# New orders on four engines, the choice of two experts in two pieces, and gate products of 1024 columns

## The chip, the cores and the metric

The kernel runs on one core of a Trainium2 chip. The metric is the device time of one execution in microseconds; the time of the kernel before is 1452.87 us, the median of three runs (1452.71 to 1453.18).

## The reference, cut to what matters

The input x is 8 x 64 x 128 x 64 (batch, rows, width, channels). Four layers follow one another, each added to its input and each with a layer norm over the 64 channels ahead of it:

```
x = x + conv_scan(ln(x), W0)        # row h = ln(x)[h] + relu(conv9(row h-1)), row after row
x = x + moe_top2(ln(x))             # 8 experts 64x64, softmax over a router, the best two of each token
x = x + conv_scan(ln(x), W1)
x = x + moe_by_expert(ln(x))        # 32 experts, each takes its best 8 of 8192 tokens of a batch
```

In `moe_top2` a token's output is the sum over its two chosen experts of share times (x times the expert's matrix, plus its bias). The convolution is a recurrence over the 64 rows: a row needs the finished row above it.

## The kernel before, in words

Rows are taken in pairs, so there are 32 pairs of 128 x 1024 (two rows of 8 batches). One iteration `t` of an unrolled loop of 38 works on seven pairs at once, each in another stage: norm 0 of pair t, convolution 0 of pair t-1, router of pair t-2, experts of pair t-3, norm 2 of pair t-4, convolution 1 of pair t-5, norm 3 and gate logits of pair t-6. A tail of some 100 us after the loop picks the best tokens and runs the last experts.

There is no scheduler. Each engine has a function `iteration` that calls the stages' pieces in the order in which the engine runs them, and semaphores tie the engines together. Each engine works strictly in that order, so a piece that waits holds all pieces behind it. The names that the text uses, with lines of the kernel before:

- PE: `conv(l, h, steps)` (L1152) is row h of a pair in convolution l, five taps of one 128x512 matmul each, in fp32 (two passes, so two records each). `turn_half` (L1126) transposes four 128x128 blocks; `carry_turn`, `ffn_turn`, `y_turn`, `dup_turn`, `hat3_turn` call it twice, `route_turn` (L1204) and `gate_turn` (L1216) are like it. `gate_spread(k)` (L1242) spreads two gates over 64 channels each, into the banks `g_ps[0]` and `g_ps[1]`, for k = 0 to 7. `expert(k)` (L1253) multiplies the gated input with two experts' matrices on half of the array's columns each. `route` (L1190) and `logit` (L1286) use small parts of the array.
- DVE: `scaled(k)` (L787) multiplies the two banks of `gate_spread(k)` with the input, giving `z_half` for `expert(k)`. `sums` and `sums_of_squares` (L734, L742) are the reductions of a norm, `inverse` (L749, L752, L755) its last three small steps. `carry_row(l, h)` (L774) finishes a convolution's row. `add_x1`, `add_x2`, `add_x3` (L792) add a layer's transposed output to its input. `choose_two` (L828 to L837) picks the best two of eight experts in 25 small instructions, `shares` (L846 to L850) makes the two shares.
- ACT copies transposes and router results out of the banks (`y_evac` L529, `dup_evac` L567, `gate_evac` L624 and others), squares (L540) and takes logarithm and exponential for a norm (`deviation`, L545 and L548).
- POOL subtracts the mean (`centre`, L416 and L424), multiplies with the inverse deviation (`scale`, L432), and makes the gates of the two experts (`gates`, L444 to L464).

All transposes share two banks, so each waits until the one before in the same bank has been read (`take_turn`). A gate spread into a bank waits until the product before has read it. The order of DVE's pieces at the end of an iteration is `scaled(7)`, `choose_two`, `shares`, `carry_row(1, 1)`; the next iteration's first transpose on PE is `carry_turn(1)`, which needs that last `carry_row`.

## Time and profile before

| what | value |
|---|---|
| median of three runs | 1452.87 us |
| the profiled execution, and its span | 1453.71 us, 1452.0 us |
| PE busy | 1275.7 us, 88% |
| DVE busy | 1155.3 us, 80% |
| POOL busy | 688.9 us, 47% |
| ACT busy | 581.7 us, 40% |
| mean granted TensorE clock | 0.959 of full speed |

The span is the time from the first to the last instruction; what lies around it is 1.7 us. PE's busy time counts matmuls whose ends are modelled and overlap, so how full PE is must be read from the distance between the starts of its instructions. In the page's 40 slices the granted clock stands at 9 tenths or more from the third slice to the 37th and falls in the tail.

### The profile page before, as it was taken

To read this page: it belongs to the slowest core of one execution; us is meant where nothing else is said; L and a number is where in the kernel's file an instruction comes from. 1 tells how busy PE (TensorE), PEld (TensorE's weight loads), DVE (VectorE), ACT (ScalarE), POOL (GpSimd) and SP (SyncE) were. 2 spreads that over 40 slices of the span, in tenths; PEclk is the share of its full clock that TensorE was granted. 3 is DMA by queue.
4 is the path that set the end of the run, shared out by engine and by line. 5 is a ranking of instruction groups with operands and counts; after the bars stand their busy time and mean duration, and the time that the engine had idled before them with its cause. 6 is when DMAs were issued, how large, how long until landed. Compare 5 with 4: busy or idle time off the path is not lost.

```text
span 1452.0 us, 19812 instructions
## 1 busy us (share of the span) xinstructions
PE 1275.7 (88%) x6474; PEld 593.5 (41%) x6474; DVE 1155.3 (80%) x2573; ACT 581.7 (40%) x1094; POOL 688.9 (47%) x675
## 2 busy tenths in 40 slices
PE   2687899999999999999999999999999999877144
PEld 1333344444444444444444444444444444333133
DVE  2467788888888888888888889898888998864664
ACT  1333344444444444444444444444544444432210
POOL 1334445545555455455455455554554544433254
PEclk9899999999999999999999999999999999999557
DMA  2000022222122222211222221222222111113710
GB/s 51 15 15 16 15 59 59 58 59 57 46 59 58 59 59 59 50 46 40 56 59 58 59 58 45 59 59 59 59 59 52 37 43 44 44 44 96 153 28 15
DMA packets 208853, 74.97 MB, mean 52 GB/s; under 512 B 138574, under 2 KB 208270, under 8 KB 208750
## 3 DMA queue, kind: packets, MB, share of 16 engines
q1 hardware_dynamic: 207469, 72.10, 20.3%
q0 software_dynamic: 1024, 1.57, 0.4%
q8 instruction: 52, 0.85, 0.3%
q14 instruction: 52, 0.42, 0.1%
q10 hardware_dynamic: 256, 0.03, 0.0%
HBM read 22.84 MB, written 50.86 MB: 51 GB/s over the span
## 4 chain that ended last, share of the span: by engine, by line
PE 28%; issue 28%; POOL 27%; DVE 12%; ACT 3%; SPq 1%; DMA 0%; POOLq 0%; DVEq 0%; ACTq 0%
PE banks L1152 11%; PE banks L1253 7%; POOL hat_tiles L432 7%; PE banks L1126 4%; POOL hat L424 4%; POOL hat_tiles L424 4%; POOL hat L432 3%; DVE z_half L787 3%; PE banks L1242 3%; ACT pair_tiles L567 2%; POOL gate_part L455 2%; POOL gate_part L461 2%; POOL gate_part L464 1%; DVE rl L818 1%; POOL ln_mean L416 1%
## 5 line engine op out<-in xcount | busy, mean ns | idle before, releaser
L1152 PE MATMUL banks<-pair_tiles,conv_w 128*128 128x512 f32 x1260 | 617.0, 598 | 9.2 <-DVE pair_tiles L774 8.0
L787 DVE TENSOR_TENSOR z_half<-banks,pair_tiles 128x512 f32<-128x512 f32 x512 | 327.7, 682 | 79.5 <-PE banks L1242 79.3
L1152 PEld LDWEIGHTS banks<-pair_tiles,conv_w 128*128 128x128 f32 x1260 | 219.1, 192 | 159.6 <-issue 123.8
L1253 PE MATMUL banks<-z_half,expert_pair_w 128*64 128x512 f32 x1024 | 249.3, 605 | 4.1 <-DVE z_half L787 4.1
L432 POOL TENSOR_TENSOR hat<-hat,ln_rstd 128x1024 f32<-128x1024 f32 x64 | 121.8, 1903 | 208.5 <-DVE ln_rstd L755 208.5
L416 POOL TENSOR_TENSOR ln_mean<-ln_sum,one_over_c 128x16 f32<-128x16 f32 x128 | 28.3, 221 | 339.3 <-DVE ln_sum L734 339.3
L742 DVE TENSOR_REDUCE ln_var<-square 128x16 f32<-128x1024 f32 x128 | 155.1, 1212 | 19.4 <-ACT square L540 19.3
L1242 PE MATMUL banks<-gate_c,spread 128*128 128x512 bf16 x512 | 157.3, 383 | 10.1 <-DVE z_half L787 9.6
L567 ACT ACTIVATE pair_tiles<-banks 64x512 f32<-64x512 f32 x256 | 151.5, 592 | 23.4 <-PE banks L1126 14.8
L432 POOL TENSOR_TENSOR hat_tiles<-hat_tiles,ln_rstd 128x1024 f32<-128x1024 f32 x64 | 121.6, 1900 | 12.2 <-DVE ln_rstd L755 12.2
L540 ACT ACTIVATE square<-hat_tiles 128x1024 f32<-128x1024 f32 x64 | 67.6, 1057 | 148.9 <-POOL hat_tiles L424 145.1
L545 ACT ACTIVATE ln_dev<-ln_var,eps 128x16 f32<-128x16 f32 x128 | 39.4, 308 | 214.2 <-DVE ln_var L742 213.4
L1253 PEld LDWEIGHTS banks<-z_half,expert_pair_w 128*64 128x64 f32 x1024 | 61.5, 136 | 154.9 <-issue 90.5
L424 POOL TENSOR_TENSOR hat_tiles<-pair_tiles,ln_mean 128x1024 f32<-128x1024 f32 x64 | 122.0, 1907 | 5.0
L1126 PE MATMUL banks<-ident,pair_tiles 128*128 128x128 f32 x768 | 107.5, 278 | 15.8 <-ACT logits L604 5.0
L1126 PEld LDWEIGHTS banks<-ident,pair_tiles 128*128 128x128 f32 x768 | 83.8, 141 | 82.6 <-issue 45.0
L734 DVE TENSOR_REDUCE ln_sum<-pair_tiles 128x16 f32<-128x1024 f32 x96 | 116.5, 1213 | 1.1
L529 ACT ACTIVATE pair_tiles<-banks 128x512 f32<-128x512 f32 x128 | 69.8, 595 | 103.9 <-PE banks L1126 103.9
L1242 PEld LDWEIGHTS banks<-gate_c,spread 128*128 128x128 bf16 x512 | 42.1, 97 | 161.8 <-issue 97.0
L774 DVE SCALAR_TENSOR_TENSOR pair_tiles<-banks,pair_tiles 128x512 f32<-128x512 f32 x126 | 86.0, 683 | 27.8 <-PE banks L1152 25.6
L792 DVE TENSOR_TENSOR pair_tiles<-banks,pair_tiles 128x512 f32<-128x512 f32 x128 | 82.4, 685 | 25.4 <-PE banks L1126 25.4
L1126 PE MATMUL banks<-ident,hat 128*128 128x128 f32 x512 | 73.0, 278 | 22.1 <-DVE rl L828 12.0
(187 smaller groups left out, 1458.0 us busy)
## 6 DMA issues: line engine op xcount, KB each, us to landing
pair_tiles<-in_x SPq DMA_DIRECT2D x32, 512.0 KB, 5.3
out_x<-x_t SPq DMA_DIRECT2D x32, 512.0 KB, 3.3
kept_rows<-x_t SPq DMA_DIRECT2D x64, 256.0 KB, 5.2
kept_rows<-hat SPq DMA_DIRECT2D x64, 256.0 KB, 3.4
pair_tiles<-in_L_ffn_weight SPq DMA_DIRECT2D x1, 2080.0 KB
conv_w<-in_L_conv_W SPq DMA_DIRECT2D x4, 80.0 KB, 2.6
bias_rest<-in_L_ffn_expert_b ACTq DMA_DIRECT2D x16, 2.0 KB
conv_w<-in_L_conv_W SPq DMA_DIRECT2D x4, 64.0 KB, 2.5
```

The lines of the kernel that those rows point to most:

```text
L424: gp.tensor_tensor(ln_out(l, n), tok(ln_source(l, n)), spread_over(ln_mean[l][:, :], C), ALU.subtract).then_inc(s_centred[l], 1)
L432: gp.tensor_tensor(ln_out(l, n), ln_out(l, n), spread_over(ln_rstd[l][:, :], C), ALU.mult).then_inc(s_hat[l], 1)
L567: nc.scalar.activation(halves(dup_c[n][p][C * copy:C * copy + C, :, :], hb), turn_ps[hb][C * p:C * p + C, :], ACT.Copy).then_inc(s_dup_c, 1)
L734: nc.vector.tensor_reduce(ln_sum[l][:, :], tok(ln_source(l, n)), AX.X, ALU.add).then_inc(s_sum[l], 1)
L742: nc.vector.tensor_reduce(ln_var[l][:, :], square[:, :, :], AX.X, ALU.add).then_inc(s_var[l], 1)
L774: nc.vector.scalar_tensor_tensor(out=carry[l][n][:, :, h, :], in0=conv_ps[l], scalar=0.0, in1=y_c[l][:, :, h, :], op0=ALU.max, op1=ALU.add ...
L787: nc.vector.tensor_tensor(z_half[(2 * k + p) % Z_BUFS][:, :], g_ps[p], halves(dup_c[n][p], k // EPAIRS), ALU.mult).then_inc(s_z, 1)
L792: nc.vector.tensor_tensor(halves(new, hb), turn_ps[hb], halves(old, hb), ALU.add).then_inc(s_new, 1)
L1126: last = turn(turn_ps[hb][:, P * i:P * i + P], tile(4 * hb + i), ident[:, :])
L1152: last = mm(conv_ps[l][:, :, lo:hi], conv_w[l][:, tap, :], src[:, :, lo + d:hi + d], start=(i == 0), stop=(i == len(SHIFTS) - 1))
L1242: mm(g_ps[p], sel, gate_c[n][:, HALF * hb:HALF * hb + HALF], start=True, stop=True).then_inc(s_g, 1)
L1253: mm(ffn_ps[hb][C * p:C * p + C, :], expert_pair_w[:, a, :], z_half[(2 * k + p) % Z_BUFS][:, :], start=False, stop=(a == EPAIRS - 1), skip ...
```

## The change

Eight calls of `scaled` in an iteration stay, but each is one instruction of 128x1024 over both banks in place of two of 128x512, and the six buffers `z_half` become three pairs. So its semaphore counts once per k: `gate_spread(k)` on both banks now waits for the whole product k-1 (before: each bank for its own half), `expert(k)` for one count, and `scaled(k)` starts when both spreads are there. `gate_spread(0)` and `gate_spread(4)` wait for their half of the gates alone, where before `ffn_bias` ahead of them waited for both. `choose_two` becomes `choose_first` (two additions of the bias and the first maximum, 12 instructions) and `choose_second` (13). Everything else that changes is the order of the calls in the four `iteration` functions.

```diff
-        z_half = [sb(f"z_half{n}", [P, HALF]) for n in range(Z_BUFS)]
+        z_pair = [sb(f"z_pair{n}", [P, 2, HALF]) for n in range(Z_BUFS)]
...
@@ scaled (DVE)
-                for p in range(2):
-                    step = 2 * G_STEPS * q + 2 * k + p
-                    dve.wait_ge(s_g, step + 1)
-                    wait(dve, s_ex, step - (Z_BUFS - 1))
-                    nc.vector.tensor_tensor(z_half[(2 * k + p) % Z_BUFS][:, :], g_ps[p], halves(dup_c[n][p], k // EPAIRS),
-                                            ALU.mult).then_inc(s_z, 1)
+                step = G_STEPS * q + k
+                dve.wait_ge(s_g, 2 * (step + 1))
+                wait(dve, s_ex, 2 * (step - (Z_BUFS - 1)))
+                hb, at = k // EPAIRS, 10 + 2 * n
+                nc.vector.tensor_tensor(z_pair[k % Z_BUFS][:, :, :], banks[:, 2:4, :],
+                                        pair_tiles[:, at:at + 2, HALF * hb:HALF * hb + HALF], ALU.mult).then_inc(s_z, 1)
@@ gate_spread (PE)
+                if a == 0:
+                    pe.wait_ge(s_gate_c, 2 * q + hb + 1)
                 for p in range(2):
...
-                    step = 2 * G_STEPS * q + 2 * k + p
-                    wait(pe, s_z, step - 1)
+                    wait(pe, s_z, G_STEPS * q + k)
@@ iteration (DVE), its end
-                scaled(7, t, par)
-                choose_two(t, par)
-                shares(t, par)
-                carry_row(1, 1, L_CONV1, t, par)
+                choose_first(t, par)
+                scaled(6, t, par)
+                choose_second(t, par)
+                scaled(7, t, par)
+                carry_row(1, 1, L_CONV1, t, par)
+                carry_row(0, 1, L_CONV0, t, par)
+                shares(t, par)
+                inverse(2, t, par)
@@ iteration (POOL), its end
-                scale(2, t, par)
-                gates(t, par)
+                gates(t, par)
+                scale(2, t, par)
```

On PE the experts 2 to 7 are the first place that the prediction speaks of (L1253 and L1256 are `expert`, L1242 and L1245 `gate_spread`, L1190 and L1192 `route`, L1286 and L1289 `logit`, L1152 and L1154 `conv`). Before:

```order
L1253 MATMUL banks<-z_half,expert_pair_w 64x512 x4
L1242 MATMUL banks<-gate_c,spread 128x512 x2
L1190 MATMUL banks<-pair_tiles,router_sb 32x256 x8
L1152 MATMUL banks<-pair_tiles,conv_w 128x8x62
L1242 MATMUL banks<-gate_c,spread 128x512 x2
L1204 MATMUL banks<-ident,pair_tiles 128x128 x4
L1152 MATMUL banks<-pair_tiles,conv_w 128x8x63
L1126 MATMUL banks<-ident,hat 128x128 x8
L1152 MATMUL banks<-pair_tiles,conv_w 128x8x63
L1152 MATMUL banks<-pair_tiles,conv_w 128x8x62
L1253 MATMUL banks<-z_half,expert_pair_w 64x512 x4
L1286 MATMUL banks<-pair_tiles,gate_bd 32x256 x8
```

Spreads, the router and convolution stand between the groups of two experts (x4). The same place on PE now, from the experts 2 to 4 to the end of the iteration:

```order
L1256 MATMUL banks<-z_pair,expert_pair_w 64x512 x6
L1192 MATMUL banks<-pair_tiles,router_sb 32x256 x8
L1245 MATMUL banks<-gate_c,spread 128x512 x2
L1154 MATMUL banks<-pair_tiles,conv_w 128x8x63
L1206 MATMUL banks<-ident,pair_tiles 128x128 x4
...
L1128 MATMUL banks<-ident,hat 128x128 x8
L1154 MATMUL banks<-pair_tiles,conv_w 128x8x62
L1154 MATMUL banks<-pair_tiles,conv_w 128x8x63
L1154 MATMUL banks<-pair_tiles,conv_w 128x8x62
L1245 MATMUL banks<-gate_c,spread 128x512 x2
L1289 MATMUL banks<-pair_tiles,gate_bd 32x256 x8
L1256 MATMUL banks<-z_pair,expert_pair_w 64x512 x6
```

The experts stand in three groups (2, 3 and 3) where there were four of 2; the router's matmuls stand right behind the second group and the logits' right ahead of the third.

On DVE the second place is the end of an iteration (L787 and L780 are `scaled`, L828 and L822 the start of the choice, L774 and L767 `carry_row`). Before, with the choice's middle cut:

```order
L787 TENSOR_TENSOR z_half<-banks,pair_tiles 128x512 x2
L734 TENSOR_REDUCE ln_sum<-pair_tiles 128x16
L787 TENSOR_TENSOR z_half<-banks,pair_tiles 128x512 x2
L828 TENSOR_TENSOR rl<-banks,router_bias 128x64 x2
L817 TENSOR_REDUCE rs<-rl 128x8 x2
L818 TENSOR_TENSOR rl<-rl,rs 128x64 x2
...
L837 TENSOR_TENSOR rs<-rs 128x16
L846 TENSOR_SCALAR rs<-rs 128x16
L848 RECIPROCAL rs<-rs 128x16
L850 TENSOR_TENSOR rs<-rs 128x16
L774 SCALAR_TENSOR_TENSOR pair_tiles<-banks,pair_tiles 128x8x64
```

The whole choice and the shares stand between the last product and the last `carry_row`. The same place on DVE now:

```order
L780 TENSOR_TENSOR z_pair<-banks,pair_tiles 128x1024
L822 TENSOR_TENSOR rl<-banks,router_bias 128x64 x2
...
L780 TENSOR_TENSOR z_pair<-banks,pair_tiles 128x1024
L829 SCALAR_TENSOR_TENSOR rl<-rl 128x64 x2
...
L832 TENSOR_TENSOR rs<-rs 128x16
L780 TENSOR_TENSOR z_pair<-banks,pair_tiles 128x1024
L767 SCALAR_TENSOR_TENSOR pair_tiles<-banks,pair_tiles 128x8x64 x2
L847 TENSOR_SCALAR rs<-rs 128x16
L849 RECIPROCAL rs<-rs 128x16
L851 TENSOR_TENSOR rs<-rs 128x16
L742 SCALAR_TENSOR_TENSOR ln_trial<-ln_var,ln_guess 128x16
```

The choice stands between the last three products in place of behind them, `carry_row(1, 1)` ahead of the shares, and the small steps of norm 2 (L742) right behind the shares. `sums(0)` (L734 above) has moved ahead of `scaled(4)`.

## Rows read from the trace of the kernel before

**Rows 1.** Stretches: length, busy of PE, PEld, DVE, ACT, POOL, clock, DMA.

```profile
730.60:769.60 39.00, 38.29 (x191) 17.57 (x190) 34.95 (x76) 17.33 (x33) 20.17 (x19) 1.00 0.22 55
30.00:75.20 45.20, 29.03 (x92) 14.03 (x91) 18.66 (x51) 11.26 (x21) 14.41 (x16) 0.84 0.06 16
```

**Rows 2.** Line L1216 in two windows: ns min/median/max, first and last start.

```profile
L1216 PE MATMUL banks<-ident_bf,gate_part x8: 218/219/230, 183.9 to 184.4; 128*128 128x128 bf16 x8
...
L1216 PE MATMUL banks<-ident_bf,gate_part x8: 218/219/229, 1201.9 to 1202.4; 128*128 128x128 bf16 x8
```

**Rows 3.** PE in order of time, 700 to 709: start us, us.

```profile
700.67 1.84 PE L1152 MATMUL banks<-pair_tiles,conv_w 128*128 128x504 f32 x4
702.35 0.59 PE L1242 MATMUL banks<-gate_c,spread 128*128 128x512 bf16 x2
702.78 2.70 PE L1152 MATMUL banks<-pair_tiles,conv_w 128*128 128x512 f32 x6
705.40 1.94 PE L1253 MATMUL banks<-z_half,expert_pair_w 128*64 128x512 f32 x8
707.27 0.61 PE L1242 MATMUL banks<-gate_c,spread 128*128 128x512 bf16 x2
707.72 1.04 PE L1126 MATMUL banks<-ident,hat 128*128 128x128 f32 x8
708.59 1.01 PE L1152 MATMUL banks<-pair_tiles,conv_w 128*128 128x504 f32 x2
```

**Rows 4.** PE in order of time, 713 to 737: router and waits.

```profile
714.06 0.66 PE L1190 MATMUL banks<-pair_tiles,router_sb 64*32 64x256 f32 x16
714.65 1.10 PE L1152 MATMUL banks<-pair_tiles,conv_w 128*128 128x496 f32 x2
...
717.30 0.60 PE L1126 MATMUL banks<-ident,hat 128*128 128x128 f32 x4
718.36 0.66 PE L1126 MATMUL banks<-ident,hat 128*128 128x128 f32 x4 [0.46 <-DVE rl L828]
...
723.09 1.96 PE L1152 MATMUL banks<-pair_tiles,conv_w 128*128 128x512 f32 x4
725.17 1.09 PE L1126 MATMUL banks<-ident,pair_tiles 128*128 128x128 f32 x8
...
735.24 1.01 PE L1152 MATMUL banks<-pair_tiles,conv_w 128*128 128x504 f32 x2
736.37 1.09 PE L1126 MATMUL banks<-ident,hat_tiles 128*128 128x128 f32 x8
```

**Rows 5.** All engines in order of time, 716 to 731: DVE and POOL.

```profile
716.77 1.27 DVE L787 TENSOR_TENSOR z_half<-banks,pair_tiles 128x512 f32<-128x512 f32 x2
...
717.23 1.90 POOL L424 TENSOR_TENSOR hat_tiles<-pair_tiles,ln_mean 128x1024 f32<-128x1024 f32 x1
...
718.60 2.47 DVE L818 TENSOR_TENSOR rl<-rl,rs 128x64 f32<-128x64 f32 x2
...
719.09 1.90 POOL L432 TENSOR_TENSOR hat_tiles<-hat_tiles,ln_rstd 128x1024 f32<-128x1024 f32 x1
...
722.31 0.35 DVE L818 TENSOR_TENSOR rl<-rl,rs 128x64 f32<-128x64 f32 x2
...
724.43 0.69 DVE L774 SCALAR_TENSOR_TENSOR pair_tiles<-banks,pair_tiles 128x512 f32<-128x512 f32 x1
724.58 0.41 POOL L444 TENSOR_TENSOR rl<-rl,rs 128x128 f32<-128x128 f32 x1 [3.58 <-DVE rs L850]
...
725.42 1.00 POOL L455 TENSOR_TENSOR gate_part<-rl 128x384 bf16<-128x384 f32 x1
...
730.93 1.22 DVE L734 TENSOR_REDUCE ln_sum<-pair_tiles 128x16 f32<-128x1024 f32 x1
```

**Rows 6.** ACT in order of time, at 708.

```profile
708.41 4.91 ACT L567 ACTIVATE pair_tiles<-banks 64x512 f32<-64x512 f32 x8
```

**Rows 7.** DVE in order of time, in the tail.

```profile
1380.95 9.63 DVE L1053 TENSOR_SCALAR logits<-banks,sel_id 128x1024 bf16<-128x1024 f32 x8
```

More of the change, by code:

```diff
@@ L33 @@
 G_STEPS = 2 * EPAIRS
-Z_BUFS = 6
+Z_BUFS = 3
 PARTS = 3
@@ L311, in all_iterations @@
                 iteration(t, t % 2)
-        def squares_before(l, t):
-            at = SQUARE_ORDER.index(l)
-            for back in range(1, len(SQUARE_ORDER) * DEPTH):
-                other, earlier = SQUARE_ORDER[(at - back) % 4], -((at - back) // 4)
-                q = t - (LN_LAG[other] + earlier)
-                if runs(q):
-                    return other, q
-            return None, None
         def ln_source(l, n):
@@ L535, in squares @@
                 act.wait_ge(s_centred[l], q + 1)
-                other, last = squares_before(l, t)
-                if other is not None:
+                if previous[0] is not None:
+                    other, last = previous[0]
                     act.wait_ge(s_var[other], last + 1)
+                previous[0] = (l, q)
                 nc.scalar.activation(square[:, :, :], ln_out(l, n), ACT.Square, scale=C ** -0.5
@@ L832, in choose_two @@
-                dve.wait_ge(s_route_sb, 2 * (q + 1))
-                first_max(lg, rs[0], first)
-                step(lambda a: v.scalar_tensor_tensor(out=lg2[:, a, :], in0=first[:, a, :], scalar=-BIG, in1=lg[:, a, :],
-                                                      op0=ALU.mult, op1=ALU.add))
-                first_max(lg2, rs[1], second)
-                v.tensor_tensor(rs[4][:, :], rs[1][:, :], rs[0][:, :], ALU.subtract).then_inc(s_diff, 1)
+                if part == 0:
+                    dve.wait_ge(s_route, q + 1)
+                    wait(dve, s_gate_part, q)
+                    by_column = turn_ps[1].rearrange("p (f x c e) -> p x c f e", f=2, x=2, c=4)
+                    for hb in range(2):
+                        v.tensor_tensor(lg[:, half[hb], :].rearrange("p (i f) e -> p i f e", f=2),
+                                        by_column[:, hb, :, :, 0:N_E],
+                                        router_bias[:, :].unsqueeze(1).unsqueeze(1).to_broadcast([P, 4, 2, N_E]), ALU.add
+                                        ).then_inc(s_route_sb, 1)
+                    dve.wait_ge(s_route_sb, 2 * (q + 1))
+                    first_max(lg, rs[0], first)
+                else:
+                    step(lambda a: v.scalar_tensor_tensor(out=lg2[:, a, :], in0=first[:, a, :], scalar=-BIG, in1=lg[:, a, :],
+                                                          op0=ALU.mult, op1=ALU.add))
+                    first_max(lg2, rs[1], second)
+                    v.tensor_tensor(rs[4][:, :], rs[1][:, :], rs[0][:, :], ALU.subtract).then_inc(s_diff, 1)
@@ L839, in shares, with choose_first, choose_second @@
+            def choose_first(t, par):
+                choose(0, t, par)
+            def choose_second(t, par):
+                choose(1, t, par)
             def shares(t, par):
@@ L940, in iteration @@
             def iteration(t, par):
+                add_x3(t, par)
                 sums_of_squares(0, t, par)
-                add_x3(t, par)
                 add_x2(t, par)
+                sums(3, t, par)
                 add_x1(t, par)
@@ L1292, in iteration @@
             def iteration(t, par):
[L1294 to L1297 removed]
                 carry_turn(1, s_x3, t, par)
[L1299 removed]
+                conv(1, 0, (0,), t, par)
+                conv(0, 0, (0,), t, par)
                 ffn_turn(t, par)
+                conv(1, 0, (2, 1), t, par)
+                carry_turn(0, s_x1, t, par)
@@ L1325, in iteration @@
-                conv(0, 1, (4,), t, par)
-                conv(1, 1, (0,), t, par)
-                expert(4, t, par)
-                expert(5, t, par)
-                gate_spread(6, t, par)
-                route(t, par)
-                conv(1, 1, (1,), t, par)
-                gate_spread(7, t, par)
-                route_turn(t, par)
-                conv(1, 1, (2,), t, par)
-                hat3_turn(t, par)
-                conv(1, 1, (3, 4), t, par)
+                expert(4, t, par)
+                route(t, par)
@@ L1337, in iteration @@
+                gate_spread(5, t, par)
+                conv(1, 1, (3,), t, par)
+                route_turn(t, par)
+                conv(0, 1, (3,), t, par)
+                conv(1, 1, (4,), t, par)
+                gate_spread(6, t, par)
+                hat3_turn(t, par)
+                conv(0, 1, (1, 2, 4), t, par)
+                gate_spread(7, t, par)
+                logit(t, par)
+                expert(5, t, par)
                 expert(6, t, par)
                 expert(7, t, par)
-                logit(t, par)
```

88 lines of the change are left out of this document (37 added, 51 removed).

## The prediction

> **What bounds the kernel now.** I read the table of stretches first. One iteration in the middle of the loop, from the start of one gate transposes to the next, lasts 39.0 us; PE is busy 38.29 of them, DVE 34.95, POOL 20.17, ACT 17.33, at the full clock, 1.00 [rows 1]. The reader is to see that all seven stages run, that PE is the fullest engine and that DVE, second, has 4 us left. The same transposes start at 183.9 and at 1201.9 us [rows 2]: 1018.0 us, or 26 iterations of 39.15 us. So the loop's full part is 70% of the time, and 1 us of an iteration is worth 26 us.
>
> The second view is PE in order of time, by the distance between starts, since busy times of matmuls overlap. In an undisturbed piece [rows 3] four records of convolution take 702.35 - 700.67 = 1.68 us, 0.42 each; a pair of spreads 0.43; eight transposes 708.59 - 707.72 = 0.87; a group of two experts 707.27 - 705.40 = 1.87. The router's 16 records take 714.65 - 714.06 = 0.59 [rows 4], and the logits' have the same shape. PE's content per iteration is then: 40 convolution records 16.8; 4 expert groups 7.48; 7 times 8 transposes 6.09, 4 more of the router 0.44, the gates' 8 of bf16 about 0.45; 8 spreads and the bias 3.87; router and logits 1.18. That is 36.3. Each change to a part of the array and back costs extra: the six records ahead of the experts take 2.62 where six times 0.42 is 2.52 [rows 3], so 0.1 on entering (five times, as the logits follow a group directly) and about the same on leaving router and logits: 0.7. Sum 37.0. The other 2.0 us of 39.04 are waits. The rows show the larger ones [rows 4]: `hat3_turn`'s second half starts 1.06 us after its first where four transposes take 0.44, released by DVE's L828 (0.6); the first transpose of an iteration comes 725.17 - 723.09 = 2.08 after four records that take 1.68, behind `carry_row(1, 1)` which started at 724.43 and took 0.69 [rows 5] (0.4); `y_turn(0)` comes 1.13 after two records that take 0.84, behind POOL (0.3). So PE bounds, with 5% of waits, and these come from DVE and POOL being late.
>
> Third, why DVE is late: its rows beside POOL's [rows 5]. Two comparisons of the choice, L818, take 2.47 us at 718.60; the same two take 0.35 at 722.31. At 718.60 POOL runs L424 (717.23, 1.90 us) and L432 (719.09, 1.90 us), and L818 ends just behind the second. A DVE step with two inputs from SBUF waits there for POOL's step to end: 2.1 us per iteration, in front of the shares and of `carry_row(1, 1)`. The product L787 at 716.77, one input from a bank, takes its 1.27 us in the same stretch.
>
> **The change part by part.**
>
> *PE's order.* No matmul is added or removed. Three expert groups stand where four did, the router's matmuls touch one of them and the logits' another. A group of two costs 1.87 of which four passes of 512 columns, 4 x 0.427 = 1.71 by the convolution's rate, are work; so a group costs 0.16 in itself, and 0.1 to enter. One group less saves 0.26; the router without an entry of its own and without a group's return saves 0.1 to 0.2. Together 0.4 (bounds 0.2 and 0.6). PE's content falls from 37.0 to 36.6.
>
> *Gate products.* Two L787 together take 1.27 to their end [rows 5]. No product of 1024 columns is in the trace; the nearest row is L1053 in the tail, which reads the same two banks and 1024 columns: eight take 9.63, 1.20 each [rows 7]. The other neighbour, a reduction of 1024 columns, takes 1.22 [rows 5]. So a product costs 1.13 to 1.28, the same as the pair within 0.1; I take 1.2 and no gain on DVE from it (at most 8 x 0.1). What is new is a wait: `gate_spread(k+1)` stands at the head of PE's queue until the whole product k is done, with convolution, transposes and experts behind it. From the end of one spread to the next PE has, in the new order, by the durations above: 3.4, 2.2, 2.0, 3.4, 3.4, 3.0 and 3.4 us of other work for k = 0 to 6. The product needs some 0.2 to start after the spread and 1.2 to 1.28. It is covered each time, tightest by 0.5 at k = 2; without cover a wait costs at most 1.5.
>
> *DVE and POOL.* Laid end to end from the first transposes (0), PE comes to the gates' transposes at 7.7, spread 0 at 9.0, `y_turn(0)` at 13.6, experts 0 and 1 at 15.8, `dup_turn` at 18.2, experts 2 to 4 and the router at 22.0 to 25.4, `route_turn` at 26.8, spreads 6 and 7 at 28.9 and 32.7, experts 5 to 7 at 33.8 to 36.5. `choose_first` follows at 27.4. POOL's last long step before it is `centre(0)`, released by `sums(0)`, which now stands ahead of `scaled(4)` and ends near 21.6; with L416 and L424 it is done near 24, and then POOL has nothing until the shares at 36. So both pieces of the choice fall into idle time of POOL, and the 2.1 us go. `carry_row(1, 1)` comes out near 35, before `carry_turn(1)` at 36.6; `hat3_turn` at 29.3 finds the router's bank read at 27.8. `dup_evac` (4.91 us [rows 6]) starts at 18.9 and ends 1 us before the router. `y_turn(0)` needs `centre(1)` and `scale(0)`: 1.22 + 2.2 + 1.9 after the start of `sums(1)` at 7.0, so 12.4 against 13.6. DVE's own content is 34.95 - 2.1 = 32.9, below PE's. No wait of those above is left at the places where it was.
>
> What is late next: `inverse(2)` now follows the shares, which release POOL's gates. Its three steps have two SBUF inputs and can wait for L444 (0.41) and its twin, at worst L455 (1.00): 0.5 to 1.5 us of DVE, in front of `add_x3`. That has 1.2 us before PE feels it. The Trainium skill bears on this, in "SBUF — State Buffer", Who interferes with whom: a DVE instruction with two SBUF inputs and a GpSimd instruction that reads SBUF block each other for a whole instruction, whichever issues first. By that rule each step of `inverse` may lose a full instruction, and it speaks against this place in the change. The trace agrees for L818 (2.47 against 0.35).
>
> *Sum.* 36.6 plus 0.5 for waits that a layout by hand does not see (bounds 0 and 2.0, those of now): 37.1. 39.15 - 37.1 = 2.05, times 26 = 53 us. Filling: from 30 to 75 us PE is busy 29 of 45 us [rows 1] and waits in chains; `carry_turn(0)` moves ahead of four taps of convolution 0 (3.4 us), for two such iterations, against choices that now stand ahead of `carry_row(0, 1)`: I take 4 (bounds -6 and +12). The partly filled iterations round the full part and the emptying: 6 (bounds -4 and +12). Tail: the same instructions, 0. Profiled execution 1453.7 - 63 = 1391; the median is 0.8 lower: 1390.
>
> **The rivals.**
>
> *The port keeps part of it.* `inverse(0)` loses its last step to `centre(1)` (1.9 us), as L818 did. Then spread 1 and 2 wait 0.1 and 0.45 for their products, and `inverse(2)` with 1.5 adds 0.3: 37.9 to 38.2. For it: POOL now starts gates and `centre(1)` right beside such steps. Against: `sums(1)` then `inverse(0)` is an order of before too. 1.1 x 26 + 8: 1416, from 1405 to 1438.
>
> *The doubled wait decides (slower).* If DVE comes to the product of k = 2 more than 0.5 us after its spread, PE stands still at spread 3, and DVE, fed by PE, is late again at 3: up to 0.6 more per product than halves cost, 8 x 0.6 = 4.8, on 36.6 and less what is hidden, 40.3: (40.3 - 39.15) x 26 = +30, 1483. For it: seven spreads have no more than 3.4 us around them. Against: DVE has 4 us idle.
>
> *The change doesn't do what it says.* The period is set by a chain through all engines (sums, `centre`, `scale`, transposes, rows) that keeps 39 us in any order: 1450 to 1456. Against: such a chain would show as PE waits of a few us in one place; they are 0.3 to 0.6 each.
>
> **How the numbers follow.** Forecast (PE-bound, 36.7 to 37.6) 0.65, 1374 to 1405. Port 0.22. Slower 0.07. No change 0.04. Better than 1374: 0.02. A measurement of this kernel tells 0.2% (2.9 us) from no change: faster 0.89, within 0.04, slower 0.07. The range 1370 to 1434 holds the forecast and nearly all of the port's case.
>
> **What would show it.** Period: gate transposes 36.7 to 37.6 us apart. Choice: L811 of the new kernel at 0.35 per two, none near 2. Product: L780 at 1.2 to 1.28 us. Groups: three-expert groups of 2.7 us, and the router within 0.1 behind one. Ends: `hat3_turn` in one piece, `carry_turn(1)` right behind the experts. Wrong would be: PE idle ahead of L1245 with DVE's L780 as releaser at several k (the slower rival), a long `inverse` step beside POOL (the port), or a period above 38.

## The result, and the profile after

The new kernel takes 1351.91 us, the median of four runs (1351.61 to 1352.91), against 1452.98 of the kernel before beside it: a ratio of 0.9306 (95% interval 0.929 to 0.9322). The forecast, 1390 us, has the right sign and the wrong size: the time lies 18 us under the lower end of the range, 1370. The profiled execution took 1351.79 us, its span is 1350.0.

The period comes first, as in [rows 2]. The line of the gate transposes in two windows (ns min/median/max, first and last start):

```profile
L1218 PE MATMUL banks<-ident_bf,gate_part x8: 219/219/220, 163.9 to 164.3; 128*128 128x128 bf16 x8
...
L1218 PE MATMUL banks<-ident_bf,gate_part x8: 219/219/219, 1117.5 to 1117.9; 128*128 128x128 bf16 x8
```

These are the same two iterations as before: 953.6 us apart, that is 26 iterations of 36.67, where one was 39.15. (In what follows, the period is this length of one iteration; the filling is the time up to the fourth gate transposes, until when not all seven stages run; the emptying is the end of the loop, when the first stages have no pair left.) One iteration in the table of stretches, beside [rows 1]:

```profile
677.40:714.10 36.70, 36.54 (x189) 18.09 (x191) 33.01 (x68) 17.64 (x33) 20.11 (x19) 1.00 0.23 58
```

PE is busy 36.54 of 36.70 us; DVE has gone from 34.95 to 33.01, the two microseconds of the choice. The ends of the loop are read from the last gate transposes and the last logits in order of time. Before:

```profile
1275.10 0.27 PE L1216 MATMUL banks<-ident_bf,gate_part 128*128 128x128 bf16 x2 [0.35 <-DVE pair_tiles L792]
...
1352.82 0.68 PE L1286 MATMUL banks<-pair_tiles,gate_bd 64*32 64x256 f32 x8 [0.78 <-ACT pair_tiles L596]
```

and now, with the first gate transposes of the run:

```profile
69.31 0.40 PE L1218 MATMUL banks<-ident_bf,gate_part 128*128 128x128 bf16 x4 [2.34 <-POOL gate_part L454]
...
1184.42 0.28 PE L1218 MATMUL banks<-ident_bf,gate_part 128*128 128x128 bf16 x2
...
1253.27 1.11 PE L1289 MATMUL banks<-pair_tiles,gate_bd 64*32 64x256 f32 x16 [0.78 <-ACT pair_tiles L589]
```

So the 102 us divide as follows (the differences of such starts, 32 gate transposes in each trace):

| part of the span | before | now | gain | forecast |
|---|---|---|---|---|
| filling: to the fourth gate transposes | 183.9 | 163.9 | 20.0 | 4 |
| 26 full iterations | 1018.0 | 953.6 | 64.4 | 53 |
| from there to the last logits | 150.9 | 135.8 | 15.1 | 6 |
| tail | 99.2 | 96.7 | 2.5 | 0 |
| span | 1452.0 | 1350.0 | 102.0 | 63 |

PE's order in the middle, with what answers to [rows 4]:

```profile
691.94 2.80 PE L1256 MATMUL banks<-z_pair,expert_pair_w 128*64 128x512 f32 x12
694.66 0.66 PE L1192 MATMUL banks<-pair_tiles,router_sb 64*32 64x256 f32 x16
...
699.09 1.04 PE L1128 MATMUL banks<-ident,hat 128*128 128x128 f32 x8
...
703.00 0.66 PE L1289 MATMUL banks<-pair_tiles,gate_bd 64*32 64x256 f32 x16
703.60 2.80 PE L1256 MATMUL banks<-z_pair,expert_pair_w 128*64 128x512 f32 x12
706.32 1.09 PE L1128 MATMUL banks<-ident,pair_tiles 128*128 128x128 f32 x8
```

Three experts take 694.66 - 691.94 = 2.72, `hat3_turn` runs in one piece, `carry_turn(1)` starts right behind the experts. From 200 to 1100 us the view of PE's waits lists none at all; before, it listed 11.1 us, of them 10.6 behind L828. On DVE, beside [rows 5]:

```profile
698.01 0.35 DVE L811 TENSOR_TENSOR rl<-rl,rs 128x64 f32<-128x64 f32 x2
...
700.96 0.35 DVE L811 TENSOR_TENSOR rl<-rl,rs 128x64 f32<-128x64 f32 x2
...
704.25 1.28 DVE L767 SCALAR_TENSOR_TENSOR pair_tiles<-banks,pair_tiles 128x512 f32<-128x512 f32 x2
...
706.23 0.40 DVE L745 SCALAR_TENSOR_TENSOR ln_trial<-ln_trial,ln_guess 128x16 f32<-128x16 f32 x1
706.66 0.33 DVE L748 SCALAR_TENSOR_TENSOR ln_rstd<-ln_trial,ln_guess 128x16 f32<-128x16 f32 x1
```

No pair of the choice's comparisons takes 2.47 any more; the clash with POOL (a DVE step that lasts as long as the POOL step beside it) has moved to the steps of `inverse(2)`, at 0.40 and 0.33.

### The profile page after: what moved, and what is told of

The parts are those of the page before. It is cut to its first block, busy times and chain, and to the rows that moved or that the text cites. A ratio compares the mean times of both kernels' runs of the same rounds, so it can differ in the third digit from the quotient of the medians.

```text
span 1350.0 us, 19274 instructions
## 1 busy us (share of the span) xinstructions
PE 1209.4 (90%) x6382; PEld 602.8 (45%) x6474; DVE 1101.0 (82%) x2317; ACT 588.8 (44%) x1094; POOL 687.0 (51%) x675
## 3 DMA queue, kind: packets, MB, share of 16 engines
q0 software_dynamic: 1024, 1.57, 0.4%
## 4 chain that ended last, share of the span: by engine, by line
PE 79%; DVE 6%; issue 6%; POOL 5%; ACT 2%; SPq 1%; DMA 0%; POOLq 0%; DVEq 0%; ACTq 0%
PE banks L1154 36%; PE banks L1256 15%; PE banks L1128 13%; PE banks L1245 8%; PE banks L1289 1%; PE banks L1192 1%; DVE z_pair L780 1%; PE banks L1206 1%; PE banks L1230 1%; PE banks L1218 1%; POOL hat_tiles L482 1%; POOL hat L414 1%; POOL hat L422 1%; DVE ln_var L735 1%; POOL out_x L495 1%
## 5 line engine op out<-in xcount | busy, mean ns | idle before, releaser
L1154 PE MATMUL banks<-pair_tiles,conv_w 128*128 128x512 f32 x1260 | 590.7, 591 | 4.6 <-DVE pair_tiles L767 3.5
L780 DVE TENSOR_TENSOR z_pair<-banks,pair_tiles 128x1024 f32<-128x1024 f32 x256 | 312.5, 1221 | 81.9 <-PE banks L1245 80.0
L1154 PEld LDWEIGHTS banks<-pair_tiles,conv_w 128*128 128x128 f32 x1260 | 219.1, 192 | 162.3 <-issue 146.6
L1256 PE MATMUL banks<-z_pair,expert_pair_w 128*64 128x512 f32 x1024 | 241.3, 602 | 0.2 <-DVE z_pair L780 0.2
L434 POOL TENSOR_TENSOR rl<-rl,rs 128x128 f32<-128x128 f32 x32 | 13.0, 406 | 376.8 <-DVE rs L851 376.8
L1245 PE MATMUL banks<-gate_c,spread 128*128 128x512 bf16 x420 | 133.2, 381 | 16.1 <-DVE z_pair L780 9.7
L1256 PEld LDWEIGHTS banks<-z_pair,expert_pair_w 128*64 128x64 f32 x1024 | 64.6, 136 | 132.7 <-issue 119.0
L1128 PEld LDWEIGHTS banks<-ident,pair_tiles 128*128 128x128 f32 x768 | 87.1, 141 | 61.4 <-issue 59.3
L1245 PEld LDWEIGHTS banks<-gate_c,spread 128*128 128x128 bf16 x512 | 43.0, 97 | 156.4 <-issue 91.1
L1128 PE MATMUL banks<-ident,pair_tiles 128*128 128x128 f32 x768 | 101.7, 275 | 3.3 <-ACT logits L597 1.9
L767 DVE SCALAR_TENSOR_TENSOR pair_tiles<-banks,pair_tiles 128x512 f32<-128x512 f32 x126 | 83.8, 683 | 22.8 <-PE banks L1154 22.4
L617 ACT ACTIVATE gate_c<-banks 128x512 bf16<-128x512 bf16 x64 | 34.7, 594 | 127.6 <-PE banks L1218 127.6
```

The lines of the kernel that those rows point to most:

```text
L767: nc.vector.scalar_tensor_tensor(out=carry[l][n][:, :, h, :], in0=conv_ps[l], scalar=0.0, in1=y_c[l][:, :, h, :], op0=ALU.max, op1=ALU.add ...
L780: nc.vector.tensor_tensor(z_pair[k % Z_BUFS][:, :, :], banks[:, 2:4, :], pair_tiles[:, at:at + 2, HALF * hb:HALF * hb + HALF], ALU.mult).t ...
L1128: last = turn(turn_ps[hb][:, P * i:P * i + P], tile(4 * hb + i), ident[:, :])
L1154: last = mm(conv_ps[l][:, :, lo:hi], conv_w[l][:, tap, :], src[:, :, lo + d:hi + d], start=(i == 0), stop=(i == len(SHIFTS) - 1))
L1245: mm(g_ps[p], sel, gate_c[n][:, HALF * hb:HALF * hb + HALF], start=True, stop=True).then_inc(s_g, 1)
L1256: mm(ffn_ps[hb][C * p:C * p + C, :], expert_pair_w[:, a, :], z_pair[k % Z_BUFS][:, p, :], start=False, stop=(a == EPAIRS - 1), skip_group_ ...
```

## The experiments

Three open questions: is the wide product worth anything; which moves carry the full part and why no wait is left; and where the 35 us at the ends come from. For the ends there were two theories, A (the transposes at the head of PE's iteration) and B (norm 0's sums early on DVE). For the full part there is a theory F: the orders fit each other so closely that a part taken back alone (put where it was before) makes a new wait. Whole orders of one engine were not exchanged: with the old PE order DVE would wait for `carry_row(1, 0)` ahead of the products on which PE's spreads wait, a deadlock; so single pieces were moved.

**Products in halves.** The new orders, each product again two instructions of 512 columns with a count each:

```diff
-                dve.wait_ge(s_g, 2 * (step + 1))
...
+                for p in range(2):
...
+                    dve.wait_ge(s_g, step + 1)
...
-                    wait(pe, s_z, G_STEPS * q + k)
+                    wait(pe, s_z, 2 * G_STEPS * q + 2 * k + p - 1)
```

> New orders, but each gate product in two halves of 512 columns with their own counts, as before. Theory (the orders make the gain, the wide product is worth nothing by itself): gate transposes 36.7 us apart, 1352 us, within 4. Rival (the wide product makes room on DVE): a period of 37 us or more and 1360 us or more.

1350.79 us in its one run, the period 36.67: no difference that can be told from 1351.91. The whole gain is the orders'; the wide product gives nothing and its doubled wait costs nothing.

**The second half of the choice late.** The new kernel with `choose_second` and the shares between `scaled(7)` and the last rows:

```diff
-                choose_second(t, par)
                 scaled(7, t, par)
+                choose_second(t, par)
+                shares(t, par)
                 carry_row(1, 1, L_CONV1, t, par)
                 carry_row(0, 1, L_CONV0, t, par)
-                shares(t, par)
```

> Changed kernel with the second half of the choice and the shares behind the last product and ahead of the two last rows of the convolutions. Theory (where the choice stands sets when the last row is ready, and PE now waits for nothing else): carry_row(1,1) comes 2 to 3 us later, PE waits 1 to 2 us for it at the head of each iteration, period 37.7 to 38.7, 1380 to 1405 us. Rival (PE-bound whatever the order on DVE): 36.7 us, 1352.

1401.93 us, period 38.28. ACT, DVE and PE at the end of an iteration, in order of time:

```profile
731.81 0.21 ACT L578 ACTIVATE rs<-rs 128x16 f32<-128x16 f32 x1 [5.14 <-DVE rs L832]
...
732.66 1.29 DVE L767 SCALAR_TENSOR_TENSOR pair_tiles<-banks,pair_tiles 128x512 f32<-128x512 f32 x2
732.88 0.70 ACT L597 ACTIVATE logits<-banks,gate_bias 128x512 f32<-128x512 f32 x1
...
733.73 1.06 PE L1128 MATMUL banks<-ident,pair_tiles 128*128 128x128 f32 x8 [1.57 <-ACT logits L597]
```

`carry_turn(1)` waits 1.57. It needs two things: the row `carry_row(1, 1)`, the first of the pair L767, which ends near 733.31 (732.66 and half of 1.29), and its bank, from which ACT's L597 must have copied the logits. That copy ends at 733.58, later than the row, and PE starts 0.15 behind it, so it is the copy that ends the wait, as the profile says; by the row alone the wait would have been 0.4 shorter. Both are late through the choice: on ACT the copy stands behind `second_share` (L578), which waited for the choice's last step (L832), and a square. The choice itself is undisturbed here (L811 0.35 a pair). So the place of the choice's second half and of the shares is worth 1.6 us an iteration, without the clash.

**Norm 0's sums early, in the kernel before.** One line moved:

```diff
                 carry_row(1, 0, L_CONV1, t, par)
+                sums(0, t, par)
                 scaled(4, t, par)
...
-                sums(0, t, par)
                 scaled(7, t, par)
```

> Kernel before, with sums(0) moved ahead of scaled(4) and nothing else. Theory of the port: POOL's mean of norm 0 is done before the choice, the two L818 take at most half of 2.47 us, and the period falls from 39.04 by 0.5 to 1.5 us: 1410 to 1440. Rival: the wait only moves, 39 us and 1450 or more. On the filling: if an early norm 0 is what shortens the iterations of the filling, the sixth gate transposes but two (183.9 us before) come 5 us or more earlier; if the transposes at the head of PE's order do, less than 2 us earlier.

1413.62 us: 39 us for one line. The period is 37.97 (987.1 / 26), the filling 176.5 in place of 183.9, which speaks for B, the emptying the same (150.7). Two groups of its trace (busy us, mean ns of one, idle us before). PE:

```profile
L1126 PE MATMUL banks<-ident,hat 128*128 128x128 f32 x512 | 67.3, 275 | 10.1 <-POOL hat L432 10.1
```

DVE:

```profile
L818 DVE TENSOR_TENSOR rl<-rl,rs 128x64 f32<-128x64 f32 x128 | 22.5, 217 | 0.0
```

Before, L818 took 679 on average, and the first group had 12.0 us more of idle time behind L828. With `sums(0)` early `centre(0)` is over before the choice starts: the clash goes without touching the choice.

**Norm 0's sums late, in the new kernel.** The reverse:

```diff
-                sums(0, t, par)
                 scaled(4, t, par)
...
                 scaled(6, t, par)
+                sums(0, t, par)
                 choose_second(t, par)
```

> Changed kernel with sums(0) moved back behind scaled(6), ahead of the choice's second half. Theory of the port: POOL's L406 and L414 meet the second half of the choice, its comparisons take up to 2 us again, carry_row(1,1) comes 3 us later, period 38 to 39 us, 1385 to 1415. Rival: PE has cover for it, 36.7 us, 1352 to 1358. On the filling: with an early norm 0 as its cause, the gate transposes at 163.9 us come 8 us or more later; otherwise less than 4.

1393.73 us, period 37.68; the filling is 178.7 in place of 163.9. POOL in an iteration, in order of time:

```profile
729.74 1.90 POOL L414 TENSOR_TENSOR hat_tiles<-pair_tiles,ln_mean 128x1024 f32<-128x1024 f32 x1
```

DVE of the same run, in the filling and in that iteration:

```profile
61.12 1.22 DVE L727 TENSOR_REDUCE ln_sum<-pair_tiles 128x16 f32<-128x1024 f32 x1 [0.27 <-issue]
...
62.78 2.10 DVE L811 TENSOR_TENSOR rl<-rl,rs 128x64 f32<-128x64 f32 x2
...
729.75 2.10 DVE L811 TENSOR_TENSOR rl<-rl,rs 128x64 f32<-128x64 f32 x2
```

PE of the same run, in the filling:

```profile
66.42 1.13 PE L1154 MATMUL banks<-pair_tiles,conv_w 128*128 128x512 f32 x2 [2.27 <-DVE pair_tiles L767]
```

In the middle `centre(0)` (729.74) meets the second pair of comparisons, 2.10 for 0.35, and the experts wait 0.7 an iteration for their products. The Trainium skill, "SBUF — State Buffer", Who interferes with whom, says that a DVE instruction with two SBUF inputs contends with a GpSimd instruction that reads SBUF; the trace agrees here as in [rows 5] (2.10 against 0.35 a pair). In the filling the sums of the next pair stand at 61.12; in the new kernel, by DVE in order of time, at 48.05:

```profile
47.45 0.69 DVE L767 SCALAR_TENSOR_TENSOR pair_tiles<-banks,pair_tiles 128x512 f32<-128x512 f32 x1 [0.38 <-ACT pair_tiles L519]
48.05 1.21 DVE L727 TENSOR_REDUCE ln_sum<-pair_tiles 128x16 f32<-128x1024 f32 x1
58.39 0.36 DVE L822 TENSOR_TENSOR rl<-banks,router_bias 128x64 f32<-128x64 f32 x2 [9.13 <-PE banks L1206]
```

A late `sums(0)` stands behind the router's wait of 9 us, an early one ahead of it, 13 us sooner; and the choice beside POOL's step then holds the row for which PE waits 2.27. That is B, and the run gives back 14.8 of the 20 us. But not all of this is the order's. Up to the fourth gate transposes the granted clock is at 1.2 GHz (0.50) for 30.7 us in this run and for 13.7 in the new kernel; if PE were busy in all the 17 us between them, that would be 8.5 us, an upper bound for the clock's part. In the kernel before it is 20.5 us, and 23.9 with `sums(0)` early, so the 7.4 us that the one line gained there came in spite of the clock.

**Four expert groups.** Expert 4 joins expert 5 and a tap of convolution 1 moves up:

```diff
-                expert(4, t, par)
+                conv(1, 1, (3,), t, par)
                 route(t, par)
                 gate_spread(5, t, par)
-                conv(1, 1, (3,), t, par)
+                expert(4, t, par)
+                expert(5, t, par)
...
-                expert(5, t, par)
```

> The new kernel with its experts in four groups of two again (0 and 1, 2 and 3, 4 and 5, 6 and 7) and everything else as it is. If a group costs what the prediction took (0.16 in itself and 0.1 to enter, with the router's matmuls no longer beside one), the period of the loop goes from 36.67 to between 36.9 and 37.1 us and the time from 1352 to about 1361 (1357 to 1364). If grouping costs nothing and the gain is only in the waits, it stays at 1352 within 2.

1395.9 us, period 37.89 (985.1 / 26): 1.2 an iteration where 0.2 to 0.4 was expected. The waits of PE from 200 to 1100 us (total, times, longest) show a part of it:

```profile
PE banks L1256 <- DVE z_pair L780: 10.9, 24, 1.6
```

An expert waits 0.45 for its product in each iteration, and the router, now between convolution and a spread, has an entry of its own: the tap ahead of it takes 715.18 - 714.13 = 1.05 where a tap is 0.84.

```profile
714.13 1.11 PE L1154 MATMUL banks<-pair_tiles,conv_w 128*128 128x504 f32 x2
715.18 0.66 PE L1192 MATMUL banks<-pair_tiles,router_sb 64*32 64x256 f32 x16
...
717.84 1.08 PE L1256 MATMUL banks<-z_pair,expert_pair_w 128*64 128x512 f32 x4 [0.45 <-DVE z_pair L780]
```

(PE in order of time, the same run.) So it changed the fit and not the group alone; the group is measured again below.

**Taps first.** The new kernel with taps of convolution 0 ahead of and between the transposes at the head of PE's iteration, and those of convolution 1 behind the gates' transposes:

```diff
+                conv(0, 0, (0, 3), t, par)
                 carry_turn(1, s_x3, t, par)
-                conv(1, 0, (0,), t, par)
-                conv(0, 0, (0,), t, par)
+                conv(0, 0, (1,), t, par)
                 ffn_turn(t, par)
-                conv(1, 0, (2, 1), t, par)
+                conv(0, 0, (2,), t, par)
                 carry_turn(0, s_x1, t, par)
...
                 gate_turn(t, par)
-                conv(0, 0, (1,), t, par)
+                conv(1, 0, (0, 2, 1, 3), t, par)
...
-                conv(0, 0, (2, 4), t, par)
```

> The new kernel with the head of PE's iteration in the manner of before: taps of convolution 0 ahead of and between carry_turn(1), ffn_turn and carry_turn(0). Theory A (the transposes at the head shorten the filling): the first gate transposes, at 69.3 us in the new kernel and 75.2 before, come 3 us later or more, at 72 to 75, and the next three intervals (94.6 us together) grow too; time 1356 to 1364. Theory B (the filling was shortened by norm 0's sums alone): first gate transposes at 69 to 70.5, three intervals 94 to 96, time 1350 to 1354.

1429.57 us, 78 over the new kernel where A expected 4 to 12. The first gate transposes come at 72.6 (69.3), as A had it. The next three intervals take 100.0 (94.6), and from the full part to the last logits it is 144.1 (135.8); but that is no more than the longer period would give there, 2.3 an iteration, so it does not show A. What neither theory had is this period, 38.98. PE's waits, 200 to 1100 us:

```profile
PE banks L1245 <- DVE z_pair L780: 16.1, 23, 0.7
PE banks L1218 <- DVE pair_tiles L785: 7.5, 23, 0.3
PE banks L1128 <- DVE pair_tiles L785: 5.7, 23, 0.2
```

The transposes stand closer together than DVE's additions need, and DVE, which now starts its additions later, is late at the products.

**Transposes first, in the kernel before.**

```diff
-                conv(0, 0, (0, 1), t, par)
                 carry_turn(1, s_x3, t, par)
-                conv(0, 0, (2,), t, par)
+                conv(0, 0, (0,), t, par)
...
-                conv(0, 0, (3,), t, par)
+                conv(0, 0, (1,), t, par)
...
-                conv(0, 0, (4,), t, par)
+                conv(0, 0, (2, 3, 4), t, par)
```

> The kernel before with carry_turn(1), one tap, ffn_turn, one tap, carry_turn(0) at the head of PE's iteration as in the new one. Theory A: first gate transposes at 72 us or earlier in place of 75.2. Theory B: 74.5 to 76. By both the period grows, since carry_turn(1) no longer has two taps (1.7 us) ahead of it while carry_row(1, 1) still stands last on DVE: 39.15 to between 40 and 41, and the time to 1470 to 1500.

1510.58 us, above the 1470 to 1500 that was expected, period 41.12. The first gate transposes stay, 75.0: alone, A gives nothing at the start. `carry_turn(1)` without taps ahead of it waits for the last row on DVE, each iteration:

```profile
716.24 1.97 PE L1126 MATMUL banks<-ident,pair_tiles 128*128 128x128 f32 x8 [2.02 <-DVE pair_tiles L774]
```

The eight transposes take 1.97 here where they take 1.09 in [rows 4], as the granted clock is 0.50 from 716.2 to 719.6. Nine such stretches, 30.7 us together, lie in the full part of this run and none in that of the kernel before; they cost up to 15 us. Iterations without one are 40.37 to 40.85 apart (the last 41.82), inside the expected 40 to 41.

**The emptying, in the kernel before.** `carry_row(1, 0)` ahead of the sums of squares of norm 3, the logits ahead of the last experts:

```diff
-                sums_of_squares(3, t, par)
                 carry_row(1, 0, L_CONV1, t, par)
+                sums_of_squares(3, t, par)
...
+                logit(t, par)
                 expert(6, t, par)
                 expert(7, t, par)
-                logit(t, par)
```

> The kernel before with two neighbours swapped on DVE (carry_row(1, 0) ahead of the sums of squares of norm 3) and the logits ahead of the last expert group on PE, as the new kernel has them. If the emptying is long because carry_row(1, 0) stands behind a reduction that waits for ACT, and because the logits stand behind two experts, the time from the last gate transposes to the last logits (77.7 us before, 68.9 in the new kernel) falls to between 71 and 74.5, with the period unchanged within 0.2 (time 1446 to 1451). If the emptying hangs on where the transposes stand on PE, it stays at 77 or more.

A miss: 1457.62 us, 75.7 from the last gate transposes to the last logits, between what the two theories expected. PE in order of time, in the emptying of this run, from `y_turn(1)`:

```profile
1316.17 1.04 PE L1126 MATMUL banks<-ident,hat_tiles 128*128 128x128 f32 x8
...
1320.61 2.80 PE L1152 MATMUL banks<-pair_tiles,conv_w 128*128 128x512 f32 x6 [0.88 <-DVE pair_tiles L774]
1324.93 1.09 PE L1126 MATMUL banks<-ident,hat 128*128 128x128 f32 x8 [1.52 <-POOL hat L432]
```

The same view at the same place in the kernel before:

```profile
1309.07 1.03 PE L1126 MATMUL banks<-ident,hat_tiles 128*128 128x128 f32 x8
...
1314.73 2.80 PE L1152 MATMUL banks<-pair_tiles,conv_w 128*128 128x512 f32 x6 [2.11 <-DVE pair_tiles L774]
1317.37 1.05 PE L1126 MATMUL banks<-ident,hat 128*128 128x128 f32 x8
```

The wait for the row goes from 2.11 to 0.88, and then `hat3_turn` waits 1.52 for POOL, whose norm 3 now has its reduction behind the row: from `y_turn(1)` to `hat3_turn` it is 8.76 where it was 8.30. What the interval after that gained is the clock's, 1.55. The table of stretches of the kernel before, granted clock third from the end:

```profile
1320.00:1337.25 17.25, 13.83 (x61) 6.92 (x60) 5.54 (x9) 4.46 (x8) 4.10 (x4) 0.90 0.39 100
```

The same stretch of work in this run:

```profile
1327.60:1343.30 15.70, 12.31 (x61) 6.22 (x60) 5.54 (x9) 4.46 (x8) 4.09 (x4) 1.00 0.39 101
```

In the loop the logits, put ahead of the experts, wait for their copy: 17.4 us of idle time before L1286 where it was 0.8.

**The last group split.** One tap of convolution 0 between experts 5 and 6, all else in place:

```diff
-                conv(0, 1, (1, 2, 4), t, par)
+                conv(0, 1, (1, 2), t, par)
                 gate_spread(7, t, par)
                 logit(t, par)
                 expert(5, t, par)
+                conv(0, 1, (4,), t, par)
```

> The new kernel with one tap of convolution 0 moved from ahead of spread 7 to between the experts 5 and 6, so that the experts stand in four groups again but nothing else comes later by more than a tap. Theory F (the 44 us of the four groups before this run were waits from orders that no longer fit, and a group in itself costs what the prediction took): the period goes from 36.67 to 36.9 to 37.05 us, the time from 1352 to 1357 to 1363. Rival (a group costs 1 us whatever stands around it): period 37.5 or more, time over 1375.

1364.17 us, a microsecond above F's 1357 to 1363, period 37.02, inside its range: a group more costs 0.35 when it delays nobody (the view of PE's waits, 200 to 1100 us, is empty here too). In order of time:

```profile
708.23 1.08 PE L1256 MATMUL banks<-z_pair,expert_pair_w 128*64 128x512 f32 x4
709.24 1.10 PE L1154 MATMUL banks<-pair_tiles,conv_w 128*128 128x496 f32 x2
710.27 1.94 PE L1256 MATMUL banks<-z_pair,expert_pair_w 128*64 128x512 f32 x8
```

Expert 5 takes 1.01 for two passes of 0.427, so 0.16 in itself; the tap takes 1.03 for 0.84, so 0.19 to come back to the whole array and to leave it again.

**Gates last on POOL.**

```diff
-                gates(t, par)
                 scale(2, t, par)
+                gates(t, par)
```

> The new kernel with POOL's scale(2) ahead of the gates, as before. The steps of inverse(2) on DVE, which take up to 0.40 and 0.33 us beside POOL's gates, then stand beside scale(2) or behind it. If they are hidden, as the prediction had it, and scale(2) and the gates have room for each other: period 36.67 within 0.1, time 1350 to 1356. If orders must fit to within the 0.07 us of waits that are left (theory F), gates that come some 2 us later on POOL push gate transposes and spread 0: period 37.5 to 39, time 1375 to 1410.

1358.66 us with the period unchanged at 36.67. L745 and L748 fall from 234 and 228 ns on average to these, so the clash beside the gates was hidden:

```profile
L745 DVE SCALAR_TENSOR_TENSOR ln_trial<-ln_trial,ln_guess 128x16 f32<-128x16 f32 x128 | 23.5, 183 | 4.4
L748 DVE SCALAR_TENSOR_TENSOR ln_rstd<-ln_trial,ln_guess 128x16 f32<-128x16 f32 x128 | 23.1, 181 | 4.4
```

So F does not hold for every part: late gates do not show in the loop. The 7 us lie at the ends, where nothing covers the gates: PE's idle time ahead of the gate transposes behind POOL goes from 2.6 to 7.6 in the whole run (the filling 166.3 against 163.9, the last two iterations 69.0 against 66.9). Of the rest, 1.7 in the emptying is the clock's, as shown below.

**Two expert groups.** Experts 0 to 3 and 4 to 7, with a fourth buffer pair:

```diff
-Z_BUFS = 3
+Z_BUFS = 4
...
                 gate_spread(2, t, par)
+                conv(1, 1, (1, 2), t, par)
+                gate_spread(3, t, par)
+                dup_turn(t, par)
+                conv(1, 1, (3,), t, par)
+                conv(0, 1, (0,), t, par)
+                gate_spread(4, t, par)
                 expert(0, t, par)
                 expert(1, t, par)
...
                 expert(2, t, par)
                 expert(3, t, par)
-                expert(4, t, par)
...
+                expert(4, t, par)
                 expert(5, t, par)
```

> The new kernel with the experts in two groups, 0 to 3 ahead of the router's matmuls and 4 to 7 at the end behind the logits, with a fourth buffer for the products (room for it by letting tiles of the setup and the tail share storage), and two taps of convolution 1 and the transposes of the router's input moved between the spreads so that each product still has 1.7 us of other work on PE. If a group less saves 0.26 as in the prediction, the period is 36.35 to 36.5 us and the time 1342 to 1349. If DVE no longer keeps up with the spreads (theory F, a misfit), the period is 37 or more and the time over 1360.

Most iterations fall to 36.41, as forecast for one group less, but the time is 1354.02 us, neither the 1342 to 1349 of the one theory nor the over 1360 of the other: it is the median of four runs (1352.56 to 1355.21), with a ratio to before of 0.9315 (0.93 to 0.9331), no better than the new kernel. Of 26 times 0.26 = 6.8 us the full part shows 3.8 (949.7 against 953.5; some intervals are longer than 36.41, the last 37.52, and PE waits for L781, the product, in three places), and the ends lose the rest: filling 165.0 against 163.9, last iterations and emptying 138.8 against 135.8, tail 97.5 against 96.7. No version run here beats the new kernel by a difference that can be told.

## Why the prediction missed

The mechanism held in the full part: PE bounds, and its waits behind DVE and POOL are gone. What failed are terms of the sum: the waits that were left in (0.5 an iteration), the filling (4), the partly filled iterations with the emptying (6) and the tail (0). Together they miss 11 + 16 + 9 + 2.5 = 38.5 us, about the distance from the forecast, 1390, to the result, 1351.91. The range was also narrower than its terms: with no waits left and both ends at their bounds of 12 the sum comes to some 1363, under the 1370 at which the range ended.

**PE's content: held.** 0.4 less was forecast, 36.6; the period is 36.67 with no wait listed. The price of a group, 0.26, is 0.26 by the two groups and 0.35 by the split one.

**Waits of 0.5: mis-sized.** What is left over the forecast content is 36.67 - 36.6 = 0.07, near the lower end of the term's bounds. This term alone is (0.5 - 0.07) x 26 = 11 us of the full part, 53 against 64.4. The 0.5 was set for what a layout by hand does not see, and nothing of that kind came. What the layout did not say is how little slack stands behind it: taken back, the choice costs 1.6 us an iteration, the sums 1.0, the grouping 1.2, the head of PE 2.3, together 6.1 where the whole change is worth 2.48. The parts are no summands; how much one pays depends on the others. ACT's new order, and the rest of DVE's, were not taken back by themselves, so their share is not known.

**Filling of 4: mis-sized, and its bound of 12 too.** It is 20. The prediction named `sums(0)` ahead of `scaled(4)` for the full part only. In the filling, where an engine's queue stands 9 us at one router result, the same move starts the next pair's norm 13 us sooner; taken back it costs 14.8, of which up to 8.5 can be the clock, and made alone in the kernel before it gains 7.4. Of the 20 themselves up to 3.4 can be the clock (20.5 us at 1.2 GHz before, 13.7 now). The item the prediction did price, the transposes ahead of the taps, costs 8.7 when taken back (3.3 + 5.4; the longer period can be all of the 5.4, the clock up to 1.7 of the 3.3), and nothing is gained by it alone. The late choice and the four groups give back 3.2 and 5.9. These parts overlap.

**Partly filled iterations and emptying of 6: mis-sized.** 15.1, over the bound of 12. Taken back, the head of PE's iteration costs 8.3 of it, the four groups 5.9, the late choice 5.0, the sums 1.0. These are not told apart from their longer periods, since this stretch is nearly four iterations long (135.8 / 36.67 = 3.7), and the runs with the choice and the sums late have some 3.4 us more at 1.2 GHz in it. About 1.7 is the clock: the last interval but one had 17.25 us at 0.90 before (above). In the new kernel:

```profile
1222.60:1237.70 15.10, 12.36 (x60) 6.33 (x61) 5.64 (x9) 4.35 (x8) 4.99 (x4) 1.00 0.41 105
```

The same instructions in the run with the gates last:

```profile
1227.00:1243.80 16.80, 14.06 (x60) 7.17 (x61) 5.67 (x9) 4.35 (x8) 4.99 (x4) 0.90 0.37 95
```

By the view of PE's waits, from the 30th gate transposes on, those behind ACT's copy of the logits fall from 5.0 to 1.9, those for a convolution's row from 4.7 to 1.8, and all that it lists from 31.6 to 25.1. The one cause that was tried in the kernel before, the row behind a reduction, brought little (150.9 to 147.6, of which 1.55 is clock). Which moves bring the rest stays open.

**Tail of 0.** 2.5, and it goes with the clock: from the last logits to the end the granted clock is 0.59 on average before and 0.61 now, that is 82.1 us at 1.2 GHz and 76.3. The traces sort by this time whatever their orders: four with 76.3 take 96.7 to 96.8 (the new kernel, products in halves, choice late, sums late), eight with 76.5 to 77.4 take 97.0 to 97.9, and the kernel before with 82.1 takes 99.2.

**Product and choice: held; inverse: under its bounds.** L780 takes 1.22 (1.2 was taken) and is worth nothing; L811 takes 0.35 a pair; `inverse(2)` loses some 0.4 us beside the gates, where 0.5 to 1.5 was forecast, and hides it. The prediction named the early `sums(0)` as what empties POOL for the choice; the one-line run in the kernel before shows that it frees the choice by itself, in the old place. What the prediction gave no price is the choice's new place, which pays through the row and the copy of the logits behind it.

**The rivals.** In the full part none came: no step of `inverse(0)` is over 0.22, and no PE wait for L780 is listed. Once, in the filling, the new kernel does what the port's rival describes (all engines, in order of time):

```profile
129.62 1.90 POOL L414 TENSOR_TENSOR hat<-pair_tiles,ln_mean 128x1024 f32<-128x1024 f32 x1
129.64 1.92 DVE L748 SCALAR_TENSOR_TENSOR ln_rstd<-ln_trial,ln_guess 128x16 f32<-128x16 f32 x1
...
133.87 0.39 PE L1245 MATMUL banks<-gate_c,spread 128*128 128x512 bf16 x1 [1.68 <-DVE z_pair L780]
```

The last step of `inverse(0)` takes as long as `centre(1)` beside it, and the next spread then waits 1.68 for its product. In the full part such a wait appears only where a piece was moved, 0.7 an iteration ahead of a spread (taps first) or 0.45 and 0.7 ahead of an expert (four groups, late sums), not 4.8.

## What to carry to other kernels

Where engines run fixed orders and the fullest one is 95% full, price a move three times: in a full iteration, in the filling, and in the emptying, by what the moved piece stood behind in each; a queue that stands still for 9 us in the filling makes a move of one line worth 7 us there in one of these kernels and up to 15 in the other. Do not sum the parts of a reordering, and do not take one back alone to learn its worth: give the content a price in a run that delays nobody, and the fit in runs that do. Before removing a wait, look for the chain that ends just behind it. Where an instruction waits for two things, compare when each ended before naming one. And before a difference at the ends goes to an order, compare the granted clock there.

## What the runs showed of the hardware

Going over to half the array's columns and back costs 0.16 in an expert group and 0.19 in a tap of convolution that stands between two of them. The Trainium skill, "TensorEngine Tiling (Array Packing)", Key Properties, says that a change of tiling mode drains TensorE; the trace agrees, with these prices. Two stretches with the same instructions differ by 1.7 us by the clock granted in them (1.00 throughout, or 0.90 on average with part of it at 1.2 GHz), so a gain of under 2 us at the ends of the loop is not to be put down to an order; in the filling of the run with the sums late the time at 1.2 GHz is 17 us longer than in the new kernel's. In the new kernel's trace 92 of 512 spreads have no record (x1 where two run).
